# A decoder's small-head attention stage: VectorE weighs first and divides behind, the output side one step later, exponential ahead of normalisation

**Trace summary.** One profiled execution on the slowest core, in us unless ns is written; L12 is line 12 of the kernel. 1 busy time (PEld: TensorE's weight loads), 2 busy tenths in 40 slices (PEclk: granted clock), 3 DMA queues, 4 the chain that ended last, 5 costly groups with the idle time before them and its releaser, 6 DMA issues. The chain is left out here.

```text
span 1871.9 us, 62566 instructions
## 1 busy us (share of the span) xinstructions
PE 1617.4 (86%) x24207; PEld 1351.3 (72%) x24207; DVE 1465.6 (78%) x3151; ACT 1002.4 (54%) x2140; POOL 1405.3 (75%) x1253
## 2 busy tenths in 40 slices
PE   4899999999998936489999999999999868919886
PEld 2788888777776825377788888888888657919776
DVE  6888988888886681588889988888888575678775
ACT  3788888877885422245555444444444362126554
POOL 3777788877776456588998998888888626767776
PEclk9999999999998957699999999999999978959999
DMA  8000024111010041444454343333433226552222
GB/s 254 11 7 9 9 84 130 30 32 31 28 32 8 2 135 42 115 122 113 119 130 101 95 98 97 97 97 97 97 96 97 57 85 205 164 164 83 74 75 56
DMA packets 159678, 158.07 MB, mean 84 GB/s; under 512 B 37758, under 2 KB 115648, under 8 KB 158768
## 3 DMA queue, kind: packets, MB, share of 16 engines
q1 hardware_dynamic: 145136, 135.11, 26.8%
q0 software_dynamic: 6704, 15.61, 2.9%
q10 hardware_dynamic: 7696, 5.58, 1.1%
HBM read 62.84 MB, written 26.71 MB: 48 GB/s over the span
## 5 line engine op out<-in xcount | busy, mean ns | idle before, releaser
L1444 POOL TENSOR_TENSOR wa_rot<-wa_rot,wa_cross 128x1024 f32<-128x1024 f32 x128 | 304.8, 2381 | 51.5 <-DVE wa_cross L1656 51.1
L412 POOL TENSOR_TENSOR sa_sd<-sa_sd,sa_mx 128x1024 f32<-128x1024 f32 x128 | 243.4, 1902 | 119.6 <-DVE sa_mx L652 119.5
L1653 DVE TENSOR_TENSOR wa_rot<-wa_ps_qk,cos 128x1024 f32<-128x1024 f32 x128 | 155.7, 1217 | 40.5 <-PE wa_ps_qk L1510 40.4
L1609 ACT COPY wa_pt<-wa_ps_svt 128x1024 f32<-128x1024 f32 x64 | 64.9, 1014 | 228.5 <-PE wa_ps_svt L1546 228.5
L600 ACT COPY sa_pt<-sa_ps_st 128x1024 f32<-128x1024 f32 x128 | 129.6, 1012 | 84.1 <-PE sa_ps_st L522 84.0
L652 DVE TENSOR_REDUCE sa_mx<-sa_sd 128x16 f32<-128x1024 f32 x128 | 154.7, 1209 | 0.1
L522 PE MATMUL sa_ps_st<-ident,sa_sd 128*128 128x128 f32 x1024 | 139.9, 280 | 15.0 <-DVE sa_sd L647 5.7
L1450 POOL TENSOR_TENSOR wa_sd<-wa_sd,wa_mx 128x1024 f32<-128x1024 f32 x64 | 121.7, 1902 | 37.4 <-DVE wa_mx L1669 37.3
L533 PEld LDWEIGHTS sa_ps_o<-sa_vbd,sa_pt 128*64 128x64 f32 x4096 | 132.0, 139 | 19.2 <-issue 11.5
L533 PE MATMUL sa_ps_o<-sa_vbd,sa_pt 128*64 128x18 f32 x4096 | 144.8, 214 | 0.8 <-DVE sa_o L681 0.8
L1510 PE MATMUL wa_ps_qk<-wa_xt,l_wk 128*128 128x128 f32 x1024 | 134.1, 285 | 12.4 <-DVE wa_cross L1656 12.3
(11 more groups left out here) (313 smaller groups left out, 4292.2 us busy)
## 6 DMA issues: line engine op xcount, KB each, us to landing
wa_whole<-wa_rot SPq DMA_DIRECT2D x1024, 64.0 KB, 2.0
choice_dram<-sa_zero_rows SPq DMA_DIRECT2D x64, 128.0 KB, 1.9
sa_ctx_t<-in_ctx_t_twice_dram SPq DMA_DIRECT2D x64, 128.0 KB, 2.1
choice<-choice_dram SPq DMA_DIRECT2D x32, 256.0 KB, 3.6
x_res<-in_x_dram SPq DMA_DIRECT2D x16, 256.0 KB, 6.6
c_index<-in_index_dram SPq DMA_DIRECT2D x2, 2048.0 KB, 7.9
xn_dram<-c_xn SPq DMA_DIRECT2D x16, 256.0 KB, 3.0
cs_ctx_t<-in_ctx_t_dram SPq DMA_DIRECT2D x16, 256.0 KB, 2.9
```

The costliest lines, as they stand in the source:

```text
L412: pool.tensor_tensor(sd[:, v % 4], sd[:, v % 4], mx[:, v % 4].unsqueeze(2).to_broadcast([P, H0, SEQ]), ALU.subtract).then_inc(sub_ready, 1)
L1444: pool.tensor_tensor(rot[n][:, v % 2], rot[n][:, v % 2], cross[n][:], ALU.add)\
L1653: dve.tensor_tensor(rot[n][:, v % 2].rearrange("p f j t -> p (f j) t"), src.rearrange("p f j t -> p (f j) t"), bc(k.cos[:], 1, 2 * QUADS), ...
```

**Old kernel.**

- median of 3 runs: 1875.1 us (1873.86 to 1879.91)
- profiled execution, its own time: 1873.79 us
- its span in the profile: 1871.9 us
- mean granted TensorE clock: 0.944 of full speed
- busy, share of the span: PE 86%, PE weight load 72%, DVE 78%, POOL 75%, ACT 54%
- busy in a stretch, self-attention 60 to 330 us: PE 263.56, PEld 215.70, DVE 239.95, ACT 228.87, POOL 212.95 of 270 us
- the same, cross-attention 360 to 630 us: PE 243.11, PEld 195.05, DVE 211.84, ACT 198.66, POOL 199.57 of 270 us

**Computes.**

```python
x = x + _L0_attn_ref(_layernorm(x), ...)                    # 16 heads of 8 features
x = x + _L0_xattn_ref(_layernorm(x), ctx_1024, ctx_1024, mask, ...)   # 16 query heads, 4 key heads
...
# self-attention
q, k, v = split(x @ Wqkv_w.T + Wqkv_b)
scores = jnp.einsum('bhsd,bhtd->bhst', q, k) / sqrt(D) * decay
attn = softmax(scores)
out = einsum('bhst,bhtd->bhsd', attn, v) @ out_w.T + out_b
...
# cross-attention: the same with keys and values from ctx, scores masked,
# and a layer norm between the values and the output projection
```

**Change tried.** Three lists of stages are put in another order, and the lag of the output side grows by one step. VectorE now runs weigh, invert (lag 8 for 7), q_copy, divide (8 for 7), maximum, then residual (9 for 8), aggregate (10 for 9) and sums (9 for 8), with the mask of every fourth step made right behind the maximum and not at the end of the step. ScalarE runs the exponential ahead of the normalisation, and the copy of the transposed o with lag 9 for 8. TensorE transposes and projects o with lag 9 for 8. Waits that count items move by one with the lags. No operation is added, removed or resized.

```diff
--- before.py
+++ after.py
@@ -463,7 +463,7 @@
                 pe.wait_ge(xn_ready, n + 1)
                 if late(n, 1):
                     pe.wait_ge(xt_ready, n)
-                if isinstance(n, int) and n == NT + 7:
+                if isinstance(n, int) and n == NT + 8:
                     pe.wait_ge(x_added, NT)
                 pe.transpose(xt_ps, xn[:, v % 2], k.ident[:]).then_inc(xt_made, 1)
 
@@ -546,12 +546,12 @@
                 if cross:
                     return
                 pe.wait_ge(ot_ready, n + 1)
-                pe.wait_ge(xt_ready, n + 8)
+                pe.wait_ge(xt_ready, n + 9)
                 pe.matmul(y_ps, ot_sb[:, v % 2], k.a_wo[:], start=True, stop=True).then_inc(y_made, 1)
 
             def step(i, u, cross):
-                for stage, behind in ((scores, 4), (project, 2), (o_transpose, 8), (x_transpose, 1), (p_transpose, 6),
-                                      (out_project, 8), (values, 7)):
+                for stage, behind in ((scores, 4), (project, 2), (o_transpose, 9), (x_transpose, 1), (p_transpose, 6),
+                                      (out_project, 9), (values, 7)):
                     n = i - behind
                     if has(n, ITEMS):
                         over = is_cross(n, cross)
@@ -603,15 +603,15 @@
                 if cross:
                     return
                 act.wait_ge(ot_made, n + 1)
-                act.wait_ge(xt_made, n + 8)
+                act.wait_ge(xt_made, n + 9)
                 if late(n, 2):
                     act.wait_ge(y_made, n - 1)
 
                 act.activation(ot_sb[:, v % 2], ot_ps, ACT.Identity, bias=k.a_bv[:]).then_inc(ot_ready, 1)
 
             def step(i, u, cross):
-                for stage, behind in ((o_copy, 8), (x_copy, 1), (p_copy, 6), (kv_copy, 2), (normalise, 0),
-                                      (exponential, 5)):
+                for stage, behind in ((o_copy, 9), (x_copy, 1), (p_copy, 6), (kv_copy, 2), (exponential, 5),
+                                      (normalise, 0)):
                     n = i - behind
                     if has(n, ITEMS):
                         over = is_cross(n, cross)
@@ -713,19 +713,19 @@
             rest = loaded_half(dve)
 
             def step(i, u, cross):
-                for stage, behind in ((weigh, 4), (q_copy, 2), (maximum, 4), (residual, 8), (aggregate, 9), (sums, 8),
-                                      (invert, 7), (divide, 7)):
+                for stage, behind in ((weigh, 4), (invert, 8), (q_copy, 2), (divide, 8), (maximum, 4), (residual, 9),
+                                      (aggregate, 10), (sums, 9)):
                     n = i - behind
                     if has(n, ITEMS):
                         over = is_cross(n, cross)
                         stage(n, n - NT if over else n, (u - behind) % SLOTS, over)
-                if u % 4 == 3 and (i < NT if isinstance(i, int) else not cross):
-                    make_mask(i, u)
+                    if stage is maximum and u % 4 == 3 and (i < NT if isinstance(i, int) else not cross):
+                        make_mask(i, u)
 
                 if isinstance(i, int) and 3 <= i <= 3 + rest.count:
                     rest.step(i - 3)
 
-            for i in range(ITEMS + 9):
+            for i in range(ITEMS + 10):
                 step(i, i % SLOTS, None)
 
 
```

**Predicted.** The prediction took a loop through ScalarE, not TensorE, to bound the small-head stage at about 4.36 us a tile. Its terms, +14 - 2 + 0 = +12 us, gave 1887 us, range 1862 to 1893.

**After the run.** Change in run time: +0.32%.

| | before | after |
|---|---|---|
| median of 23 runs each | 1878.0 us | 1883.56 us |
| ratio to before, 95% interval | | 1.0032 (1.0019 to 1.0046) |
| profiled execution, span | 1871.9 us | 1877.9 us |
| mean granted TensorE clock | 0.944 | 0.945 |
| distance between two copies of the transposed probabilities (line 600), median of self-attention, of cross-attention | 4.36, 4.36 us | 4.47, 4.47 us |

A forecast was written before the change was run, and what follows sets the result against it.

The forecast's parts named there:

- a loop through ScalarE: Small-head stage: copy of transposed probabilities, normalisation, exponential, transposition, next copy close at 4.37 us and set the period, not TensorE.
- The price per step: Small-head stage: transposition of x waits for the normalisation, so the probabilities start one transposition later, 0.86 / 8 = 0.11 us.
- The number of steps: Small-head stage: the 0.11 us was charged on 128 steps, 14 us in all.
- What the rest of the change gives back: Small-head stage: 16 x 0.1 = 2 us back from every fourth self step; later output side well under 1 us.
- two steady windows: Small-head stage: 200 us each of self-attention and cross-attention, from which a period of about 4.36 us was read.
- The sum: Whole kernel: +14 - 2 + 0 = +12 us, giving 1887 us.
- The band that got the chance of 0.7: Whole kernel: slower by over 0.3%; within 0.3% got 0.1 and faster by over 0.3% got 0.2.
- The rival: Small-head stage: VectorE's path from values through division to weighing limits; 41 us saved, 1834 us; faster by over 0.3%: 0.2.

**Why the prediction was right, and which terms were mis-sized.**

- **The main cause.** The kernel is slower because the exponential was put ahead of the normalisation on ScalarE. TensorE transposes x first and the probabilities behind it, so both wait until the normalisation has ended, where only the exponential had to end before. That adds the time of one transposition to a loop that sets the period, 4.36 to 4.47 us a tile. With this swap alone the kernel took 1888.11 us (ratio 1.0055, 1.0036 to 1.0074); with the swap alone undone in the changed kernel it took 1872.58 us (0.9964, 0.9949 to 0.9979). Shown from both sides.
- **What bounds the stage.** The prediction took a loop through ScalarE as the limit: copy of the transposed probabilities, copies of k and v, normalisation, exponential, transposition. Right: with the normalisation moved out of it into a wait of ScalarE the kernel took 1852.14 us (0.9862), at 4.27 and 4.07 us a tile in self-attention and cross-attention. TensorE's own work was not the limit, although its matmul side was busy 98% of a stretch of self-attention (263.56 of 270 us): with one transposition more a step the kernel before kept its median of 4.36 to 4.37 us. The Trainium skill, in "Perfetto Trace Analysis", section Identifying the Most-Contended Engine, takes the engine with the highest occupancy for the bottleneck and judges TensorE by MFU (the share of its peak arithmetic that is used) or by the busy share of its weight loads. In self-attention VectorE was busy 89% (239.95 of 270 us) and the weight loads 80% (215.70 of 270 us), yet reordering VectorE left the steady period at 4.36 us, and reordering ScalarE, busy 85%, moved it to 4.47 us. On this stage the measurement decides against the rule; the advice of the same page's section Optimization Strategy, to find what the gaps of an engine wait on, does lead to the loop if it is followed on TensorE.
- **The price per step.** Forecast 0.11 us, from an eighth of the eight transpositions' 0.86 us; measured 4.47 - 4.36 = 0.11 us. A second copy of that transposition took the period of the changed kernel from 4.47 to 4.58 us and left that of the kernel before at 4.36 us, so the price is paid where the normalisation ends last. On the copies' distances the step was right.
- **The number of steps: too many.** The prediction multiplied by 128 and got 14 us. The swap alone lengthened the stretch from first to last copy by 9.6 us (570.3 for 560.7; 8.1 us by the medians of the runs). Distance by distance the traces of the kernel before and of that with the swap alone show where it fell: 88 of the 127 distances before were the steady 4.36 to 4.37 us, and these grew by 9.6 us together, 0.11 us each. The other 39 came out even in sum. Those in which a mask was made (4.47 to 4.48 us before) mostly stayed there or grew by 0.05 us, and the first six (up to 5.51 us) did not grow in sum; something longer held them. Where the program's loop of eight steps turns, distances of 4.44 us grew to 4.54 and 4.60 us. The drain at the end (4.05 us and less), in which no x is left to transpose, grew nowhere, and one distance in it fell from 4.03 to 3.15 us.
- **What the rest of the change gives back: right in sign, too small, and the larger part overlooked.** The prediction gave 2 us, 0.1 us in each of 16 steps in which VectorE makes a mask, and nothing elsewhere. All of the change but the swap gave 7.5 us by the runs (1872.58 for 1880.06 us, interval 4 to 10 us) and 3.1 us up to the last copy in the traces. (The other 4 us stand in neither trace of the stage; the two profiled executions differ by 1.9 us in all.) The mask steps did fall by 0.11 us, from 4.47 to 4.36 us, except where the loop turns in the same step; the stretch from the 17th copy to the 65th fell by 0.9 us. The first six distances fell by 3.5 us, 29.64 to 26.18 us, and the ten behind them grew by 1.4 us, mainly one of them (6.19 for 4.59 us), for a reason that was not looked into. The step that failed was to read the period from two steady windows, so that the first steps, where statistics, mask and division pile up ahead of the weighing, were not seen. That VectorE's order does this and not the later output side is read from the timelines; no run parts the two.
- **The sum.** 12 us forecast, 6 us measured. The two misses have the same sign: a loss over-counted by about 4 us and a gain under-counted by at least 1 us. That the forecast of 1887 us lies only 3.4 us above the measured 1883.56 us is in part luck: it was counted from 1875.1 us, the median of three runs, and the median of 23 runs of the same kernel is 1878.0 us. The band that got the chance of 0.7, slower by over 0.3%, was also met only just: the ratio is 1.0032, and its interval, 1.0019 to 1.0046, reaches below 1.003.
- **The rival.** It held that VectorE's path through division and weighing was the limit, which gave 1834 us. It fell: with division put behind the weighing and ScalarE's order left alone, VectorE waited for the scores (36.1 us in 200 us) and the period stayed at 4.36 us.

**What to carry to other kernels.**

Close the loop before moving anything: if the rows from one copy to the next, each released by the one ahead of it, add up to the period, that loop is the first candidate for the limit, whatever the busy shares say. Doubling one short operation on the loop and off it tests that: here the period grew by 0.11 us and by nothing. Swapping two operations inside a loop saved nothing here, since one step of the consumer takes both results; it added what stands between the two uses, one transposition of 0.11 us. To shorten such a loop, take an operation out of it into a wait of the same engine, and count the steps that the loop really holds, not all of them.

**What the runs showed of the hardware.**

**A few more instructions on TensorE in one stage made a later loop stall.** With one more transposition a step in the small-head stage, the kernel before took 1949.2 us (1878.0 without it) and the changed kernel 1972.85 us (1883.56 without it). In the traces 71 and 85 us of this are lost behind the stage, in code that was not touched. In the wide-head attention TensorE stood still for several microseconds, waiting for nothing that the profile shows. Its waits of 700 to 1300 us, with the second transposition on the kernel before:

```profile
PE wa_ps_qk L1511 <- issue: 37.1, 12, 5.8
```

and before, the same matmuls under their line number there:

```profile
PE wa_ps_qk L1510 <- issue: 0.9, 5, 0.2
```

The queue that carries instructions shows the cause's other end. With the second transposition on the kernel before, and then before:

```profile
q8 instruction: 165, 2.70, 0.6%
```

```profile
q8 instruction: 74, 1.21, 0.3%
```

The program grew by 256 executed instructions of 62566, and the queue carried 91 packets more, each of 16.4 KB (2.70 MB / 165); on the changed kernel it was 174 packets. When they come settles what they do. Before, this queue carried no packet at all from 889 to 1462 us, while the wide-head loop ran; with the second transposition it carried 88 from 890 to 1515 us. Each of the ten longest of these gaps (4.7 to 5.8 us, 51 us together) has two such packets, which start within 1.8 us of the gap's start. So the loop's instructions are now loaded again and again, and TensorE stands still meanwhile. The other 20 us are TensorE's busy time in this loop, 591.24 for 571.44 us: behind each of these gaps the granted clock, 1.00 (2.4 GHz) all through this loop before, stands at 0.50 (1.2 GHz) for some microseconds. The Trainium skill, in "Runtime: NRT & Kernel Launch", section Terms, says that an engine's instruction memory is refilled in blocks of 16 KiB, and the packets agree. The kernels that only reorder stages all show 74 packets. At what length or place of the code the loading sets in was not tried. An experiment that adds instructions must therefore be judged in its own stage, by the trace.

**The mask operation took 0.79 us before and 0.42 us after**, the same operation on the same data (means of 12, self-attention). Before, VectorE began it while GpSimd's subtraction was running:

```profile
207.85 1.90 POOL L412 TENSOR_TENSOR sa_sd<-sa_sd,sa_mx 128x1024 f32<-128x1024 f32 x1 [1.04 <-DVE sa_mx L652]
...
209.27 0.77 DVE L704 SCALAR_TENSOR_TENSOR mask_all<-sa_mask_in,future 128x256 bf16<-128x256 int32 x1
```

After, it began ahead of it:

```profile
208.45 0.42 DVE L704 SCALAR_TENSOR_TENSOR mask_all<-sa_mask_in,future 128x256 bf16<-128x256 int32 x1
208.61 2.02 POOL L412 TENSOR_TENSOR sa_sd<-sa_sd,sa_mx 128x1024 f32<-128x1024 f32 x1 [1.23 <-DVE sa_mx L652]
```

The Trainium skill, in "SBUF — State Buffer", section SBUF: two separate sides, says that a VectorE operation with two SBUF inputs and a GpSimd operation that reads SBUF lock each other out: whichever starts first holds the shared ports for its whole length. The traces agree, in both directions. In the three kernels that make the mask at the end of the step (the kernel before, with the swap alone, with the second transposition) the mask began during a subtraction 45 times, took from 0.56 to 1.15 us, and ended 0.28 us behind the subtraction every time, however early it had begun. After, in 13 cases the mask began 0.16 us ahead of the subtraction, and the subtraction took 2.01 us in place of its usual 1.90 us.
